# Clears after the identity copies, the mask as three bf16 parts in one product, and a new order on all five engines

## The edit

Four things change together.

1. POOL clears two buffers instead of four and only after DVE's copies of the identity (`clears()`, which waits for `ident_copies`). DVE itself clears `rows_sel` and the new 128-partition `mask_sb` first.
2. The mask lies three times in `mask_sb`, at partitions 0, 64 and 96 (three DMAs instead of one). POOL scales it and splits it into a bf16 value and two bf16 remainders, in five steps that wait for one another (`mask_scaled_p`); the product of `mask_in_rows` is then one of bf16 instead of fp32.
3. Some steps go to other engines: row sums of batches 1 and 2 from DVE to ACT; the rounding of ctx of batches 1 and 2 from DVE to PE and ACT; three of four `weight_out` from ACT to DVE; the last weight rounding from POOL to ACT; block 0's `hidden_round` from POOL to DVE and block 3's from DVE to POOL.
4. All engines' lists are in a new order. The power-of-two factor that `rows_sel` and `coef_up` carried moves into ACT's copy of ctx and `amax_c_up`.

```diff
+    PART_ROWS = (0, 64, 96)
-    SUM_BY_ACT = ()
-    SUM_BY_DVE = (0, 1, 2, 3)
+    SUM_BY_ACT = (1, 2)
+    SUM_BY_DVE = (0, 3)
-    CQ_BY = "DDDA"
-    W_BY = "PPPP"
+    CQ_BY = "DAAA"
+    W_BY = "PPPA"
-    WO_BY = "AAAD"
-    HR_BY = "PDPDPPPP"
+    WO_BY = "DDDD"
+    HR_BY = "DDPPPPPP"
...
-            sp.dma_start(mask_sb[:, :], mask.rearrange("b o n -> (o b) n")).then_inc(mask_in, 16)
+            sp.wait_ge(mask_clear, 1)
+            for row in PART_ROWS:
+                sp.dma_start(mask_sb[row:row + B, :], mask.rearrange("b o n -> (o b) n")).then_inc(mask_in, 16)
...
-            pool.memset(rows_sel[:, :, :], 0.0).then_inc(sel_clear, 1)
-            pool.memset(b1_rows[:, :], 0.0).then_inc(rows_clear, 1)
-            pool.memset(uT[:, :, :, :], 0.0).then_inc(rows_clear, 1)
-            pool.memset(mask_s[:, :], 0.0).then_inc(rows_clear, 1)
             pool.wait_ge(half_done, 1)
-            pool.wait_ge(rows_clear, 3)
+
+            def clears():
+                pool.wait_ge(ident_copies, 4 + PARTS)
+                pool.memset(b1_rows[:, :], 0.0).then_inc(rows_clear, 1)
+                pool.memset(uT[:, :, :, :], 0.0).then_inc(rows_clear, 1)
...
-            def mask_scaled():
-                pool.wait_ge(mask_in, 16)
+            def mask_scaled_p():
+                pool.wait_ge(mask_in, 16 * PARTS)
                 pool.wait_ge(scale_x_done, 1)
-                pool.wait_ge(scale_c_done, 1)
-                pool.tensor_scalar(mask_s[0:B, :], mask_sb[:, :], scale_x[0:B, 0:1], scale_c[0:B, 0:1],
-                                   ALU.mult, ALU.mult).then_inc(mask_s_done, 1)
+                pool.wait_ge(scale_c_down_done, 1)
+                pool.tensor_scalar(mask_s[:, :], mask_sb[:, :], scale_x[:, 0:1], scale_c_down[:, 0:1], ALU.mult, ALU.mult)\
+                    .then_inc(mask_s_done, 1)
+                pool.wait_ge(mask_s_done, 1)
+                pool.tensor_copy(mask_parts[:, :], mask_s[:, :]).then_inc(mask_part_done, 1)
+                mid, low = PART_ROWS[1], PART_ROWS[2]
+                pool.wait_ge(mask_part_done, 1)
+                pool.tensor_tensor(mask_rest[mid:, :], mask_s[mid:, :], mask_parts[mid:, :], ALU.subtract)\
+                    .then_inc(mask_rest_done, 1)
+                pool.wait_ge(mask_rest_done, 1)
+                pool.tensor_copy(mask_parts[mid:, :], mask_rest[mid:, :]).then_inc(mask_part_done, 1)
+                pool.wait_ge(mask_part_done, 2)
+                pool.tensor_tensor(mask_parts[low:, :], mask_rest[low:, :], mask_parts[low:, :], ALU.subtract)\
+                    .then_inc(mask_part_done, 1)
+                pool.wait_ge(mask_part_done, PARTS)
...
+            def weight_round_a(m, n):
+                act.wait_ge(w_inv_done, m + 1)
+                act.wait_ge(w_in[m][n], 16)
+                flat = (w1_sb, w2_sb)[m][:, :, :].rearrange("p c n -> p (c n)")[:, n * F:(n + 1) * F]
+                nc.scalar.activation(wq[:, m, n * F:(n + 1) * F], flat, ACT.Copy, scale=w_inv[:, m:m + 1])\
+                    .then_inc(wq_done["A"], 1)
...
-                nc.scalar.activation(cq[:, b].rearrange("p k n -> p (k n)"), p_C, ACT.Copy).then_inc(cq_done["A"], 1)
+                nc.scalar.activation(cq[:, b].rearrange("p k n -> p (k n)"), p_C, ACT.Copy, scale=DOWN).then_inc(cq_done["A"], 1)
...
+            V.memset(mask_sb[:, :], 0.0).then_inc(mask_clear, 1)
+            V.memset(rows_sel[:, :, :], 0.0).then_inc(sel_clear, 1)
             dve.wait_ge(ident_done, 1)
...
-            for b in range(B):
-                V.tensor_scalar(rows_sel[0:B, b], ident_f[0:B, b:b + 1].broadcast_to([B, P]), 1.0 if CQ_BY[b] == "A" else DOWN,
-                                None, ALU.mult).then_inc(ident_copies, 1)
+            for row in PART_ROWS:
+                V.tensor_copy(rows_sel[row:row + B, :, :],
+                              ident_f[row:row + B, row:row + B].rearrange("p (b o) -> p b o", o=1).broadcast_to([B, B, P]))\
+                    .then_inc(ident_copies, 1)
...
-                pe.wait_ge(mask_s_done, 1)
+                pe.wait_ge(mask_part_done, PARTS)
...
-                M.matmul(p_A[:, :, :], rows_sel[:, b], mask_s[:, :].rearrange("p (o n) -> p o n", o=1).broadcast_to([P, J, D]),
+                M.matmul(p_A[:, :, :], rows_sel[:, b], mask_parts[:, :].rearrange("p (o n) -> p o n", o=1).broadcast_to([P, J, D]),
                          start=True, stop=True)
...
             warm_c(HEAD_WARM, 0)
+            spread_c()
+            warm_c(4, 0)
             spread_x()
-            warm_c(42, 0)
-            spread_c()
-            warm_c(11, 0)
+            warm_c(23, 0)
             weight_sums(0)
+            ctx_round(1)
             x_round(0)
+            warm_c(2, 1)
             mask_in_rows(0)
-            weight_T(0, 0)
             weight_sums(1)
+            warm_c(9, 1)
             first_product(0)
...
```

More of the change, by code:

```diff
@@ L108, in gated_fp8_bitnet @@
         ones_f = sb("ones_f", [P, P])
-        rows_sel = sb("rows_sel", [P, B, P])
+        rows_sel = sb("rows_sel", [P, B, P], BF16)
         minus_half = sb("minus_half", [P, T])
@@ L249, in gated_fp8_bitnet @@
         w_fac_done = sem("w_fac_done")
-        wq_done = {e: sem(f"wq_done_{e}") for e in "PD"}
+        wq_done = {e: sem(f"wq_done_{e}") for e in "PDA"}
         wT_psum = sem("wT_psum")
@@ L496, in hidden_round_p @@
                                    ALU.add, ALU.mult).then_inc(hq_done["P"], 1)
+            clears()
             x_mean(0)
@@ L698, in _ @@
             norm_squares(2)
+            xT_out(3)
             gelu(0)
[L700 removed]
+            norm_T_out(1)
             squares(0)
[L702 removed]
+            scale_T_out(1)
+            norm_squares(3)
             gelu(1)
[L704 removed]
             squares(1)
[L706 removed]
             norm_T_out(2)
@@ L711, in _ @@
             squares(2)
+            gelu(4)
             squares(3)
-            gelu(4)
             norm_T_out(3)
+            gelu(5)
+            scale_T_out(3)
             squares(4)
-            scale_T_out(3)
-            gelu(5)
             squares(5)
@@ L786, in largest_c, with mask_scaled_d @@
                 V.reciprocal(scale_c[:, :], amax_c[:, :]).then_inc(scale_c_done, 1)
+            def mask_scaled_d():
+                dve.wait_ge(mask_in, 16 * PARTS)
+                dve.wait_ge(scale_x_done, 1)
+                dve.wait_ge(scale_c_down_done, 1)
+                V.tensor_scalar(mask_s[:, :], mask_sb[:, :], scale_x[:, 0:1], scale_c_down[:, 0:1], ALU.mult, ALU.mult)\
+                    .then_inc(mask_s_done, 1)
+                dve.wait_ge(mask_s_done, 1)
+                V.tensor_copy(mask_parts[:, :], mask_s[:, :]).then_inc(mask_part_done, 1)
+                mid, low = PART_ROWS[1], PART_ROWS[2]
+                dve.wait_ge(mask_part_done, 1)
+                V.tensor_tensor(mask_rest[mid:, :], mask_s[mid:, :], mask_parts[mid:, :], ALU.subtract)\
+                    .then_inc(mask_rest_done, 1)
+                dve.wait_ge(mask_rest_done, 1)
+                V.tensor_copy(mask_parts[mid:, :], mask_rest[mid:, :]).then_inc(mask_part_done, 1)
+                dve.wait_ge(mask_part_done, 2)
+                V.tensor_tensor(mask_parts[low:, :], mask_rest[low:, :], mask_parts[low:, :], ALU.subtract)\
+                    .then_inc(mask_part_done, 1)
+                dve.wait_ge(mask_part_done, PARTS)
             def diagonal_x():
@@ L1263, in _ @@
             warm_c(HEAD_WARM, 0)
+            spread_c()
+            warm_c(4, 0)
             spread_x()
[L1265 to L1267 removed]
+            warm_c(23, 0)
             weight_sums(0)
+            ctx_round(1)
             x_round(0)
+            warm_c(2, 1)
             mask_in_rows(0)
[L1271 removed]
             weight_sums(1)
+            warm_c(9, 1)
             first_product(0)
             x_round(1)
+            ctx_round(2)
             mask_in_rows(1)
+            weight_T(0, 0)
+            first_product(1)
+            ctx_round(3)
             weight_T(0, 1)
             x_round(2)
[L1278 removed]
+            mask_in_rows(2)
+            norm_T(0)
             weight_T(1, 0)
[L1280 to L1293 removed]
+            first_product(2)
+            scale_T(0)
+            x_round(3)
+            hidden_product(0)
+            mask_in_rows(3)
+            weight_T(1, 1)
+            norm_T(1)
+            first_product(3)
+            warm_c(7, 3)
+            scale_T(1)
+            hidden_product(1)
             hidden_product(2)
```

224 lines of the change are left out of this document (106 added, 118 removed).

## The computation

```python
x1 = x + tanh(g_xattn) * (fp8(layernorm(x)) @ fp8(ctx) + mask)       # x, ctx: (4, 256, 256)
y  = x1 + tanh(g_ffn) * bitlinear(gelu(bitlinear(layernorm(x1), w1, b1)), w2, b2)
# fp8(v): one scale 448/max|v| for the whole tensor, rounded to float8_e4m3, scaled back
# bitlinear(v, w, b): each row of layernorm(v) is rounded to whole numbers with the scale 127/max|row|,
#                     w is rounded to -1, 0, 1 with the scale mean|w|, then a product and a bias; w1 is 1024x256
```

## The kernel as it stood

| what | value |
|---|---|
| device time, median of 3 runs | 70.39 us (69.98 to 70.42) |
| the profiled execution's own time | 69.4 us |
| its span, first to last instruction | 67.5 us |
| PE busy | 53.8 us |
| DVE busy | 57.2 us |
| ACT busy | 50.7 us |
| POOL busy | 50.3 us |

### Its profile

The page is one execution under the profiler, slowest core; times in us unless marked ns, Lnnn a source line. Parts: engine busy times, 40 slices in busy tenths (PEclk is TensorE's granted clock), DMA queues, the critical chain, the costliest instruction groups (busy, mean ns, idle before and its releaser), DMA issues. The chain is left out here.

```text
span 67.5 us, 1584 instructions
## 1 busy us (share of the span) xinstructions
PE 53.8 (80%) x503; PEld 39.6 (59%) x506; DVE 57.2 (85%) x148; ACT 50.7 (75%) x105; POOL 50.3 (74%) x100
## 2 busy tenths in 40 slices
PE   0007998999972999996899999897989979876940
PEld 0007997998652968971344454545865568754920
DVE  1996999958999999997879899389999999999550
ACT  5107799999977286793399999999979999966300
POOL 6932299891993799897998889898878478989000
PEclk9999999999999999999999999999999999999999
DMA  0899989982010000000000000000000100323222
GB/s 0 199 368 329 338 198 370 391 352 37 3 3 3 5 0 0 0 5 10 5 0 0 0 0 0 0 0 10 0 0 29 49 0 0 104 98 119 83 76 79
DMA packets 6192, 5.50 MB, mean 81 GB/s; under 512 B 2084, under 2 KB 5544, under 8 KB 6184
## 3 DMA queue, kind: packets, MB, share of 16 engines
q1 hardware_dynamic: 6184, 5.40, 25.2%
HBM read 4.33 MB, written 1.05 MB: 80 GB/s over the span
## 5 line engine op out<-in xcount | busy, mean ns | idle before, releaser
L1081 PE MATMUL p_hT<-ident_b 128*128 128x128 bf16 x161 | 12.2, 243 | 5.5 <-DVE x_sum L744 5.5
L1081 PEld LDWEIGHTS p_hT<-ident_b 128*128 128x128 bf16 x161 | 11.5, 110 | 5.9 <-issue 5.5
L940 DVE TENSOR_REDUCE h_mx<-h_sqv 128x1 f32<-128x1024 f32 x8 | 9.6, 1211 | 0.3 <-ACT h_sqv L657 0.3
L1196 PE MATMUL p_h<-w1T,x1qT 128*128 128x512 bf16 x29 | 8.9, 379 | 0.4 <-ACT uT L644 0.2
L657 ACT ACTIVATE h_sqv<-h,h_sum 128x1024 f32<-128x1024 f32 x8 | 9.1, 1139 | 0.1
L649 ACT ACTIVATE h<-p_h,s_f 128x1024 f32<-128x1024 f32 x8 | 8.8, 1096 | 0.0
L495 POOL TENSOR_SCALAR hq<-h,h_nm,h_ar 128x1024 int16<-128x1024 f32 (+1 forms) x6 | 7.0, 1166 | 0.5
L579 ACT ACTIVATE x_sqv<-x_sb,x_sum 128x256 f32<-128x256 f32 x8 | 4.0, 497 | 3.9 <-DVE x_sum L744 3.9
L1127 PE MATMUL p_X<-diag_x,xn 128*128 128x128 f32 x32 | 6.4, 302 | 0.2 <-DVE diag_x L790 0.2
L1197 PE MATMUL p_h<-b_rows,uT 128*128 128x512 bf16 x16 | 6.1, 379 | 0.1
L421 POOL TENSOR_SCALAR wq<-w_sb,w_inv 128x1024 int16<-128x1024 f32 x4 | 4.9, 1222 | 1.6 <-DVE w_inv L818 1.5
(11 more groups left out here) (135 smaller groups left out, 151.6 us busy)
## 6 DMA issues: line engine op xcount, KB each, us to landing
w_sb<-in_L_ffn_w_dram SPq DMA_DIRECT2D x4, 512.0 KB, 6.2
ctx_sb<-in_ctx_dram SPq DMA_DIRECT2D x4, 256.0 KB, 4.4
out_dram<-y SPq DMA_DIRECT2D x8, 128.0 KB, 1.7
...
b_rows<-b_parts SPq DMA_DIRECT2D x9, 2.0 KB, 2.0
...
b_sb<-in_L_ffn_b_dram SPq DMA_DIRECT2D x1, 4.0 KB, 4.4
```

What stands on the lines that cost most here:

```text
L940: V.tensor_reduce(h_mx[:, t:t + 1], h_sqv[:, t % SQ], AX.X, ALU.max).then_inc(h_mx_done, 1)
L1081: M.matmul(bank[:, 0:P], ident_b[:, :], ident_b[:, :], start=True, stop=True)
L1196: M.matmul(p_h[t % 2][:, n], x1qT[:, b, j, k], w1T[:, k, cols], start=(k == 0), stop=False)
```

## Measured

The edit saved 3.1% of the run time.

The changed kernel takes 67.43 us (median of 4 runs, 67.35 to 67.51); the kernel before took 70.19 beside it (4 runs, 69.2 to 70.42). Over the faster executions alone, 69.2 and 69.98 of the kernel before and all four of the changed one, the ratio is 0.969, with a 95% interval from 0.959 to 0.978: 3.1% faster.

A forecast was written before the change was run, and what follows sets the result against it. No engine was full; three stretches bound the kernel: start, way to the first gelu, and end with POOL's nearly gapless list. Span 67.5 - 0.4 = 67.1, own time 69.0, plus 1.0 gives 70.0 us; range 68.7 to 71.2.

The forecast's parts named there:

- add-back: Final sum: the profiled execution lay 0.99 us below the median, so 1.0 was added to the own time of 69.0.
- the forecast: The main case, chance 0.45: median 70.0 us, with bounds from 69.4 to 70.6.
- The start: Up to `scale_x`: undisturbed identity copies let `x_sum` start at 3.6, 1.1 us earlier; `scale_x` at 15.2 instead of 15.27.
- The gain of the start is used up: Ahead of `scale_x`: ACT's added sums and DVE's ctx reductions take the 1.1 us; 0.1 is left.
- The mask: Five POOL steps: ready at 19.3, two steps pushed by 0.35 each beside DVE; first product 20.55 instead of 21.48.
- From there to the first gelu: First product to first gelu: 13.1 us, bounds 12.0 to 13.9, PE nearest to full; gelu at 33.65 instead of 34.44.
- The end: Behind the first gelu: 15.7 us to POOL's power at 49.35, POOL's last rounding ending at 62.05 instead of 62.46.
- the clash with the rounding of block 1: Near the end: DVE's rounding starts together with POOL's power and costs POOL 0 to 0.5 us; 0.2 taken.
- POOL ends last: At the end: POOL's list runs almost without a gap, so earlier gains count only by advancing its power or shortening its list.
- The head comes through undisturbed: Rival, chance 0.22: mask at 18.55, first product 20.3, first gelu 32.9, time about 69.0 us.
- PE slows down in the head: Rival, chance 0.11: PE's clock falls in an idle 2.4 us; first product at 22 to 23, time 71 to 71.7.
- POOL and DVE in each other's way: Rival, chance 0.22: mask delayed to 20.4, first product 21.65, time 71.1; decided if `c_big` issues before POOL's third mask step ends.

The follow-up runs named there:

- before_warm: Kernel before with 24 warm products in PE's idle 1.59 us ahead of the first product; 68.95 to 69.55 us, 69.29 against 69.3 at the same clock.
- sums_dve: Changed kernel with 96 instead of 68 warm products at the start and all row sums of x on DVE; 67.42 us, against 67.7 with the 96 alone.
- old_order: Changed kernel's clears and mask parts with the tables and engine orders of the kernel before; 73.1 us, all executions at a clock of 0.93 to 0.95.
- res2_early: Changed kernel with DVE's first residual of batch 2 put ahead of a copy of part of the second weight; 67.39 us.
- mask_fp32: Changed kernel with the mask left in fp32: only the first of POOL's five mask steps, and an fp32 mask product; 70.3 us.
- hq1_late_w: Changed kernel with 96 instead of 68 warm products at the start and DVE's rounding of block 1 behind the maximum of block 4; 68.07 us.
- no_warm9: Changed kernel without the nine warm products ahead of the first product; 67.18 us once at clock 1.00, three executions at 0.95 to 0.97 at 68.5 to 69.8.
- mask_d: Changed kernel with 96 instead of 68 warm products at the start and the five mask steps on DVE instead of POOL; 68.46 us.

## Afterwards

### Why the prediction was wrong

- **The add-back failed first.** "I add the difference back" put 1.0 us on the sum. The profiled execution, 69.4, had a full clock. The three runs of the median, 69.98 to 70.42, have no clock on record, but lie with the 33 executions at 0.975 (69.99 to 70.97). So that 1.0 was the lower clock of some executions of the kernel before, which the changed kernel had in 2 of 16; `before_warm` shows its cause. The sum on the profiled execution alone was 69.0; the other 1.5 is in the terms below, and would have left the result outside the forecast by itself.
- **The start.** `x_sum` came at 3.54 (3.6 predicted), the copies at 0.2 each, the three new ones at 1.31 together: right. "The gain of the start is used up" was half right. `scale_x` ended at 14.77, not 15.2, because DVE's part ended at 13.02 and not 13.6. The chain was the predicted one: ACT's sums and the squares of batch 1 (DVE could go on at 7.44; 7.7 predicted), then DVE's reductions. `sums_dve` adds that without ACT's sums DVE's own list would be as long. The clears alone are worth 0.7 to 1.4.
- **The mask** was ready at 18.86 (19.3 predicted): from its earlier start, 4.1 us of steps as predicted. Both of the disturbed steps show: `mask_rest` takes 1.12 beside `c_big` and the cast behind it 0.74 beside `cq`, 0.67 and 0.40 where nothing disturbs them (`old_order`). First product 20.00 for 20.55.
- **From there to the first gelu**, 12.59 for 13.1. That PE would be nearest to full was right, and it decided (`res2_early`, `mask_fp32`). Its added work came as predicted (0.91 for 0.95). The term was mis-sized by the waiting that fell away, 1.3 where 0.8 was taken: PE's idle time went from 0.89 to 0.11, and the gelu, which had stood 0.54 behind PE's last product (33.90) for ACT's squares, now follows it at once.
- **The end.** 15.41 to the power for 15.7, and the clash with the rounding of block 1 took 0.5, its upper bound (1.52 for 1.02), where 0.2 was taken; the rest is as predicted. "POOL ends last" was true of the order of events, but not that its list is what sets the time: 2.8 us less on POOL ahead of that power brought it only 0.24 forward. What a shorter list behind the power is worth stays open, since `hq1_late_w` put off DVE's rounding in exchange.
- **The rivals.** "The head comes through undisturbed" was nearest, with the first gelu at 32.9 for 32.59, but it carried the added 1.0 too. "PE slows down in the head" is real: 2 of 16 executions of the changed kernel have a clock of 0.95 and are 2.4 us longer, and two profiles with the same head show the fall there (`no_warm9`, `mask_fp32`). The argument against it, that PE idled 1.59 without slowing down, came from one execution that kept its clock; 33 of 72 did not. "POOL and DVE in each other's way" showed its sign (`c_big` began at 16.03, ahead of the third mask step) but not its price: the mask's steps lost 0.8 together, about the 0.7 of the forecast. In `mask_d` it came true. The Trainium skill, "SBUF — State Buffer", section "Who interferes with whom", says that DVE's casts in two-port modes and its steps with two SBUF inputs exclude a GpSimd instruction that reads SBUF; `mask_d` agrees (the cast takes 1.10 and the subtraction behind it 1.22 beside the weight roundings), while in the changed kernel the pairs that still meet cost 0.34 to 0.45 each.

So of the 2.57 us of error 1.0 is the add-back, 1.4 is the span (65.7 for 67.1) and the rest lies around it (1.8 outside the span for 1.9, and a profiled execution 0.08 above its median). Of the 1.4, 1.06 is there at the first gelu (32.59 for 33.65) and the rest by the end.
